# Four PSUM banks for the expert tiles and one for the projections, in the second layer of a two-layer recurrent kernel

## What was changed

From tile 14 on all projections use bank 1, and expert tiles take banks 2 to 5 instead of 3 to 5, so a transpose waits for the weighing of the expert tile four before its own. The projection of tile `g + 1`, and ScalarE's copy out of it, move behind the first expert step of tile `g`, and the projection then waits for the product of tile `g`. For each fourth tile VectorE's maxima move behind the product of the next tile, and ScalarE's exponentials behind the next tile's first expert step and the copy. Tiles below 14 keep their order and banks.

```diff
+        def qkv_bank(g):
+
+            return banks[1 + g % 2 if g < G1 else 1]
+
...
             def copy_T(k):
                 act.wait_ge(d_T.sem, d_T.at(k, 1))
-                av_(x2T[k % 2], banks[3 + k % 3][:, 0:P], ACT.Copy).then_inc(d_xT.sem, 1)
+                av_(x2T[k % 2], banks[2 + k % 4][:, 0:P], ACT.Copy).then_inc(d_xT.sem, 1)
...
             def tile1(g):
-                if g + 1 < NTILE:
+                if g < G1:
                     copy_kv(g + 1)
-                if 1 <= g <= NTILE and on_pe(g - 1):
+                if 1 <= g <= G1:
                     exps(g - 1)
                 if g < G1:
                     copy_parts(g)
                 for k in steps(g)[:1]:
                     expert_step(k)
+                if G1 <= g < NTILE - 1:
+                    copy_kv(g + 1)
+                if G1 < g <= NTILE and on_pe(g - 1):
+                    exps(g - 1)
...
             def tile1(g):
 
-                if G1 < g <= NTILE and on_pe(g - 1):
-                    maxima(g - 1)
-                    less_maxima(g - 1)
                 for i in range(NB):
                     if g == i * TB + TB + 3:
                         heads_out(i)
...
-                if 1 <= g <= G1:
+                if 1 <= g <= NTILE and on_pe(g - 1):
                     maxima(g - 1)
                     less_maxima(g - 1)
...
             def rows_T3(k):
                 pe.wait_ge(d_x[k % NX2], (k // NX2 + 1) * 16)
-                if k in (1, 2):
-                    pe.wait_ge(b_avv.sem, b_avv.at(G1 - 3 + k, 1))
-                if k >= 3:
-                    pe.wait_ge(d_y.sem, d_y.at(k, -2))
-                nc.tensor.transpose(banks[3 + k % 3][:, 0:P], x2s[k % NX2][:, 0:P], ident[:, :]).then_inc(d_T.sem, 1)
+                if k in (2, 3):
+                    pe.wait_ge(b_avv.sem, b_avv.at(G1 - 4 + k, 1))
+                if k >= 4:
+                    pe.wait_ge(d_y.sem, d_y.at(k, -3))
+                nc.tensor.transpose(banks[2 + k % 4][:, 0:P], x2s[k % NX2][:, 0:P], ident[:, :]).then_inc(d_T.sem, 1)
...
             def qkv1(g):
                 if g >= 2:
-                    pe.wait_ge(b_qk.sem, b_qk.at(g, -1))
-                mm(banks[1 + g % 2][:, 0:3 * P], xT_all[:, g // TB, g % TB * P:(g % TB + 1) * P], wqkv_sb[:, :], start=True, stop=True).then_inc(b_qkvp.sem, 1)
+                    pe.wait_ge(b_qk.sem, b_qk.at(g, -1 if g < G1 else 0))
+                mm(qkv_bank(g)[:, 0:3 * P], xT_all[:, g // TB, g % TB * P:(g % TB + 1) * P], wqkv_sb[:, :], start=True, stop=True).then_inc(b_qkvp.sem, 1)
...
             def tile1(g):
-                if g + 1 < NTILE:
+                if g < G1:
                     qkv1(g + 1)
...
                 for k in steps(g)[:1]:
                     expert_step(k)
+                if G1 <= g < NTILE - 1:
+                    qkv1(g + 1)
```

## The program it belongs to

```python
def attn1(x, Wqkv, Wproj, bproj):              # 16 heads, 8 features each
    q, k, v = split(x @ Wqkv.T)                # per token and head
    scores = einsum('bnhd,bngd->bnhg', q, k) / 8
    out = einsum('bnhg,bngd->bnhd', softmax(scores), v)
    return out.reshape(b, n, 128) @ Wproj.T + bproj

def ffn1(x, ...):                              # 8 experts, two per token
    cw = the two largest of softmax(x @ gate_w.T + gate_b), else 0
    return sum over e of cw[e] * ((relu(relu(x @ w1[e] + b1[e]) @ w2[e] + b2[e])) @ w3[e] + b3[e])

x = x + attn0(layernorm(x)) * silu(ffn0(layernorm(x)))
xn = layernorm(x)
return x + attn1(xn) * silu(ffn1(xn))
```

## Baseline

| | |
|---|---|
| time, median of 3 runs | 1109.32 us (1108.64 to 1109.85) |
| profiled execution | 1107.91 us, span 1106.1 us |
| busy share of the span: TensorE matmul | 81% |
| VectorE | 71% |
| GpSimd | 50% |
| ScalarE | 45% |
| granted TensorE clock, mean | 0.926 of full speed |

### One profiled run, no edit

How to read it: one execution, slowest core, us unless ns; L and a number is a source line. 1 busy time by engine, 2 the same in 40 slices (tenths; PEclk the granted TensorE clock), 3 DMA queues, 4 the chain that set the end, 5 groups by cost and what they waited for, 6 DMA issues and landing times.

```text
span 1106.1 us, 21579 instructions
## 1 busy us (share of the span) xinstructions
PE 899.2 (81%) x6471; PEld 780.7 (71%) x6472; DVE 780.8 (71%) x1524; ACT 495.0 (45%) x1437; POOL 554.9 (50%) x399
## 2 busy tenths in 40 slices
PE   0859999799999999956837887888988888888841
PEld 0335655599999999956816776777877777787740
DVE  6837777566666666649578997886666787666785
ACT  1325666444343434326601224555555555555421
POOL 0164555122222222234106773678777777877785
PEclk9979999899999999985568999999999999999985
DMA  9997000001111111133003113444444444444174
GB/s 255 239 224 126 26 29 27 15 26 37 36 36 33 36 31 32 36 79 86 1 0 102 55 54 79 125 132 122 126 128 133 121 132 134 128 125 116 44 181 123
DMA packets 117991, 98.65 MB, mean 89 GB/s; under 512 B 12121, under 2 KB 111333, under 8 KB 117920
## 3 DMA queue, kind: packets, MB, share of 16 engines
q1 hardware_dynamic: 108608, 80.84, 30.3%
q0 software_dynamic: 9312, 16.94, 4.9%
HBM read 65.76 MB, written 34.26 MB: 90 GB/s over the span
## 4 chain that ended last, share of the span: by engine, by line
PE 59%; DVE 17%; issue 7%; POOL 6%; DMA 3%; ACT 3%; SPq 3%; POOLq 0%; DVEq 0%; ACTq 0%
PE bank L1347 12%; PE bank L1358 11%; DVE bank L1054 5%; POOL xs L554 5%; PE bank L1470 4%; PE bank L1301 4%; PE bank L1302 4%; DVE work L1047 3%; PE bank L1410 3%; PE bank L1402 3%; PE bank L1281 3%; PE bank L1276 2%; DMA xs<-work 2%; PE bank L1396 2%; PE bank L1459 2%
## 5 line engine op out<-in xcount | busy, mean ns | idle before, releaser
L536 POOL TENSOR_TENSOR work<-work 128x2048 f32<-128x2048 f32 x50 | 203.7, 4073 | 90.8 <-PE bank L1470 90.7
L519 POOL DMA_INDIRECT gs<-work x72 | 71.1, 988 | 200.4 <-DVE work L977 196.2
L1047 DVE TENSOR_TENSOR work<-bank,work 128x2048 f32<-128x2048 f32 x64 | 145.8, 2279 | 0.2 <-ACT work L735 0.2
L1347 PE MATMUL bank<-work 128*128 128x128 f32 x1152 | 142.0, 277 | 0.0
L1358 PE MATMUL bank<-wts,work 128*128 x1152 | 140.2, 275 | 0.0
L1470 PEld LDWEIGHTS bank<-ident,work 128*128 128x128 f32 x1024 | 116.5, 143 | 28.1 <-issue 18.0
L1347 PEld LDWEIGHTS bank<-work 128*128 128x128 f32 x1152 | 136.2, 194 | 0.0
L1358 PEld LDWEIGHTS bank<-wts,work 128*128 128x128 f32 x1152 | 134.2, 192 | 0.0
L1470 PE MATMUL bank<-ident,work 128*128 128x128 f32 x1024 | 124.2, 275 | 11.0 <-DVE work L1086 9.0
L559 POOL DMA_INDIRECT gs<-wm,work x91 | 90.9, 999 | 20.9 <-issue 15.2
L643 ACT ACTIVATE work<-bank 128x128 f32<-128x128 f32 x72 | 20.0, 278 | 154.2 <-PE bank L1339 154.2
(11 more groups left out here) (219 smaller groups left out, 1869.3 us busy)
## 6 DMA issues: line engine op xcount, KB each, us to landing
work<-in_wl SPq DMA_DIRECT2D x182, 193.5 KB, 2.5
wts<-gs SPq DMA_DIRECT2D x16, 512.0 KB, 7.2
xs<-work SPq DMA_DIRECT2D x13, 458.5 KB, 12.8
work<-xs SPq DMA_DIRECT2D x91, 65.5 KB, 2.1
xs<-work SPq DMA_DIRECT2D x8, 580.5 KB, 12.3
work<-xs SPq DMA_DIRECT2D x72, 64.5 KB
x_all<-in_x SPq DMA_DIRECT2D x8, 512.0 KB, 7.2
out<-x_all SPq DMA_DIRECT2D x16, 256.0 KB, 2.3
```

The lines of the kernel that those rows point to most:

```text
L536: nc.gpsimd.tensor_tensor(av[g % 2].rearrange("p (g h d) -> p g h d", g=H, h=H), a_b, v_b, ALU.mult).then_inc(b_avp.sem, 1)
L1047: v.tensor_tensor(prod[g % 2].rearrange("p (h g d) -> p h g d", h=H, g=H), q_b, k_b, ALU.mult).then_inc(b_qk.sem, 1)
L1347: last = mm(banks[2 + 2 * b + e][:, c * P:(c + 1) * P], wc[b][:, e, c * P:(c + 1) * P], xsT[b], start=True, stop=True)
```

## Forecast, written ahead of the run

TensorE and VectorE were taken to hold each other up, with TensorE's idle share, 58 us, as the limit. The sum was 1109.3 - 51 + 14 = 1072 us, expected between 1057 and 1098, with chance 0.87 for faster.

## Timing with the edit

Faster: a run takes 1.4% less time than it did.

The kernel takes 1094.06 us (median of three runs, 1091.16 to 1096.88) against 1109.32 us: a ratio of 0.9863, 95% interval 0.982 to 0.9905. It is 1.4% faster, with the interval clear of 1: a gain of 15 us where 37 us were forecast, 22 us above 1072 us. The profiled execution took 1096.88 us, its span 1095.1 us.

What follows compares the result with a forecast made beforehand.

Steps and rivals of the forecast that it cites:

- a fourth bank takes away TensorE's wait for the second weighing: Expert tiles' first transpose: asks for a weighing one step older, so most of its 51.3 us in 44 waits goes.
- VectorE's product of the next tile fits inside its 4.07 us wait for the scores: VectorE, once a round: the next tile's product runs while the maxima wait for scores, 46.7 us in 12 waits.
- TensorE's idle share, about 58 us, is the limit: TensorE from tile 14 on: idle 14.8% of about 390 us, 58 us, which limits the gain.
- the projection's wait and ScalarE's added copies cost about 14 us: Projection waiting for the same tile's product, about 0.8 us a round, and delayed transposed copies, perhaps 0.4: about 14 us.
- 1.2 us were counted: Added cost in each of twelve rounds: about 0.8 us for the projection's wait, perhaps 0.4 us for delayed transposed copies.
- GpSimd's later multiply costs nothing: GpSimd's multiply of the fourth tile: starts some 3 us later, but its result is wanted three tiles on; counted nothing.

## Afterwards

### Why the forecast of the gain fell short

The forecast was 1072 us, from 1109.32 us, and the change brought 1094.06 us. The direction was right. The shortfall comes from one step; another term was too large and hid part of it.

- **That a fourth bank takes away TensorE's wait for the second weighing.** Right. That wait was 51.3 us in 44 times before and does not occur after. With the change's orders kept, three banks, and the row loads two expert tiles later, the kernel took 1108.82 us; with four banks and those row loads, 1053.34 us. The bank does it only together with the new order of VectorE's maxima: with the old order and four banks, and the row loads later, TensorE waited 14.9 us in 11 times for a weighing.
- **That VectorE's product of the next tile fits inside its 4.07 us wait for the scores.** Right. The wait fell from 46.7 to 13.5 us. With the maxima put back ahead of the product, and row loads later in both, the kernel took 1074.56 us against 1053.34 us.
- **That TensorE's idle share, about 58 us, is the limit, and its work would run nearly without a break.** Right as a limit. With the weights in time TensorE was busy for 98.90 of 100 us, and the kernel gained about 55 us (1108.4 us for the kernel before in the same comparison).
- **That the projection's wait and ScalarE's added copies cost about 14 us.** Mis-sized. The projection waited 0.7 us in all in the changed kernel, and TensorE's wait for ScalarE's relus (L710), none before, was 1.6 us in 10 times. With the row loads later TensorE had 1.3 us idle in 100 from 700 to 800 us (98.71 us busy), whatever the reason, which is under 0.4 us a round where 1.2 us were counted. The projection's wait did show, 13.1 us in 13 times, where the maxima were put back ahead of the product.
- **That GpSimd's later multiply costs nothing, as its result is wanted only three tiles on.** This is the step that failed. It asked who reads the multiply's result, and not what stands behind the multiply in GpSimd's queue. Two scatters stand there; a row load waits for a scatter to land, and the weights of the next expert tile stand behind that row load in the program of SyncE, which issues both loads. The term was put at nothing; with the exponentials put back, and so the multiply early again, the kernel took 1060.57 us, 33 us less.

That 1094.06 us is no further from 1072 us is partly luck: with the failed step out of the way the kernel comes out below the forecast, at 1060.57 us, or 1053.34 us with the row loads later, as the 14 us were hardly paid.

The main cause of the shortfall is therefore late weights. From 690 to 1060 us of the changed kernel TensorE waited 27.8 us for them in 11 waits, none before; loading rows two expert tiles later, and nothing else, cut this to 1.9 us and the time to 1053.34 us. What set off most of it was the move of the exponentials behind the next tile's expert step and copy: with that alone undone the kernel took 1060.57 us, and TensorE waited 10.1 us from 690 to 1010 us; why these stay no run shows. In the kernel before, the later row loads changed nothing (1108.51 us).

The wait costs more than its own length. From 716.56 to 1004.05 us nine rounds of the changed kernel take 31.94 us each, and the same nine with the row loads later 27.95 us. The three among them in which the clock did not fall took 30.36 us on average, so of these 4.0 us, by estimate, about 2.4 are the wait and 1.6 the clock. After the wait that ended at 739.90 us, the granted clock was 0.52 for 5.8 us, about the lower of the two levels, 1.2 of 2.4 GHz, and a sum over heads took 3.28 us where it takes 1.75 us at the upper one. The Trainium skill, in "TensorE: Matmul & The Clock Gate", section "HAM oscillation — how this bites in real kernels", describes a loop in which waits for DMA between groups of matmuls put the array back at its lower clock in every pass. The trace agrees in seven of ten rounds, as here, with 0.52 granted behind the wait and 1.00 in the busy stretches on either side; it differs in the other three, where the clock stayed at 1.00 behind waits of 2.42 to 3.12 us.

SyncE's issuing alone does not explain the late weights. The Trainium skill, in "DMA: Bandwidth & Descriptors", section "Issuing engines are not separate DMA queues", says that issuing from several engines saves only the sequencer's issue time, which is usually small relative to the transfer. In the round shown it was not small: from the issue of the row load at 734.30 us to the start of the weights' last transfer at 736.82 us SyncE took 2.5 us, and the transfer 3.04 us. But SyncE issues the same loads when the row loads come later, and TensorE then waited 1.9 us. What went away is SyncE's wait for scatters ahead of row loads, with the weights behind them: 93.9 us in 40 times between 690 and 1010 us in the changed kernel, none with the row loads later. Nor were there fewer bytes to move: 98.65 MB in both kernels.

### What to carry to other kernels

When an instruction is moved to a later place because its result is wanted late, follow the queue behind it as well as its result: here a multiply for which GpSimd idled 2.59 us held back two scatters, and through them a load that had nothing to do with it. A load queue that serves two streams in one program order is only as early as the later one; give the stream that may wait the longer lead, and do so before freeing the engine that reads the other. A new order can be worth nothing without the buffer that lets it work (1108.82 us here, with the row loads later), and 55 us with it (1053.34 us), so judge the two together.

### What the runs showed of the hardware that was not expected

Waits of the same length had different consequences for the clock. In the changed kernel two waits for weights of 3.12 us ended at 805.29 and at 899.91 us. Busy time and granted clock right behind each (the stretch, its length, busy us and instructions of TensorE's matmuls and weight loads, VectorE, ScalarE and GpSimd, granted clock, DMA share, GB/s):

```profile
805.29:810.00 4.71, 4.71 (x38) 4.39 (x39) 3.59 (x5) 1.25 (x4) 2.42 (x2) 1.00 0.59 155
899.90:905.00 5.10, 5.09 (x20) 4.38 (x21) 3.13 (x4) 1.01 (x3) 0.91 (x1) 0.50 0.59 153
```

TensorE is busy without a break in both, and does 38 matmul instructions in the first and 20 in the second. A shorter wait, 2.38 us up to 994.95 us, was followed by 0.70. Of the ten rounds, the three without such a fall took 30.11 to 30.81 us, and six of the seven with one 31.55 to 34.03 us (the seventh, the first of all, 30.20 us; with the row loads later the first round is shorter too, 26.16 us). The changed kernel's three runs spread over 5.7 us where those before spread over 1.2 us; chance falls of the clock may be the reason, but their mean granted clocks (0.909, 0.915 and 0.913 at 1096.88, 1094.06 and 1091.16 us) do not order them, and no run here separates it.
